# Packed ring positions, moved bias work and residual adds on GpSimd in a six-layer graph network

### What does this kernel compute?

```python
def _sage_layer(x, src, dst, Wl, bl, Wr):
    ssum = segment_sum(x[src], dst); deg = segment_sum(1, dst)
    return (ssum / clip(deg, 1)[:, None]) @ Wl + bl + x @ Wr
def _graph_conv(x, W, b, src, dst, norm_src, norm_dst, act):
    out = segment_sum((x @ W)[src] * norm_src[:, None], dst) * norm_dst[:, None] + b
    return relu(out) if act else out
...
h = relu(_layernorm(x))
x = x + sage3(relu(sage2(relu(sage1(h)))))
h = relu(_layernorm(x))
x = x + gcn3(gcn2(gcn1(h)))        # gcn1 and gcn2 with relu
```

### What was edited?

Three things. (1) The two ring positions of each block are packed into one word when the table is made, and DVE loads one word for each block, then masks and shifts it in registers. (2) The preparation cuts the biases before it makes the keys, and SP places a SAGE layer's bias parts five blocks before the layer's end instead of after it; in SAGE1 and SAGE2 the order of DVE's stages within a step is another. (3) In SAGE3 POOL adds `x` to the rows of odd blocks, DVE to those of even blocks, each kind with a semaphore of its own; statistics move behind the scale, and POOL's gathers are queued 8 blocks ahead of its adds.

```diff
+ring_pair = sb("ring_pair", [1, BLOCKS], I32)
+s_res = [sem("s_res_even"), sem("s_res_odd")]
+def residuals(turn, k):
+    return turn * 2 + (k // 2 + 1)
...
 # SyncE
 def keep_rows(ph, t, k, r, b):
-    sp.wait_ge(s["res_added"], done("res_added", ph, t, k))
+    sp.wait_ge(s_res[k % 2], residuals(t, k))
...
 def store(t, k, r, b, u):
     store_rows(ph, t, k, r, b)
+    if ph in SAGES and isinstance(b, int) and b == BLOCKS - 5:
+        place_bias(ph)
...
 for_ring(sp, stages)
-if ph in SAGES:
-    place_bias(ph)
...
 # GpSimd
+def odd_residual(t, k, r, b, u):
+    if k % 2 == 0:
+        return
+    pool.wait_ge(s["combined"], done("combined", ph, t, k))
+    pool.wait_ge(s_row_in[r], lap_done(ph, u, r))
+    pool.tensor_tensor(row_bufs[r], row_bufs[r], part[k][:, :], ALU.add).then_inc(s_res[1], 1)
-for_ring(pool, [(0, gather)])
+for_ring(pool, [(0, odd_residual), (8, gather)] if ph == SAGE3 else [(0, gather)])
...
 # ScalarE, prod_out
-    act.wait_ge(s["res_added"], before("res_added", ph, t, k))
+    if not (isinstance(t, int) and t == 0):
+        act.wait_ge(s_res[k % 2], residuals(t - 1, k))
...
 # VectorE, preparation
+by_tile = ring_at[:, 0:TILES].rearrange("p (b j) -> p b j", j=PAIR)
+step(dve.tensor_scalar(by_tile[:, :, 1], by_tile[:, :, 1], RING_BITS, None, ALU.logical_shift_left))
+step(dve.tensor_tensor(ring_pair[:, :], by_tile[:, :, 0], by_tile[:, :, 1], ALU.bitwise_or))
...
+cut_bias()
 make_keys()
-cut_bias()
...
 # VectorE, layers
 def load_starts(t, k, r, b, u):
-    blocks = 2 if isinstance(b, int) else RING
-    if (r - first_slot) % blocks == 0 or isinstance(b, int) and b == 0:
-        _, values = nc.values_load_multi_w_load_instructions(
-            ring_at[0:1, bass.ds(b * PAIR, blocks * PAIR)], engines=[dve.engine], ...)
-        for n in range(blocks):
-            ring_starts[(r + n) % RING] = values[n * PAIR:(n + 1) * PAIR]
+    _, (both,) = nc.values_load_multi_w_load_instructions(
+        ring_pair[0:1, bass.ds(b, 1)], engines=[dve.engine], ...)
+    ring_starts[r] = (both & (RINGP - 1), both >> RING_BITS)
...
 def l_residual(t, k, r, b, u):
-    add_residual(ph, t, k, r, u)
+    if k % 2 == 0:
+        add_residual(ph, t, k, r, u)
...
 # SAGE3
-(1, l_add(0)), (3, l_combine), (1, l_add(1)), (2, l_residual), (0, l_invert), (2, l_statistics), (0, l_scale),
+(1, l_add(0)), (3, l_combine), (1, l_add(1)), (0, l_invert), (2, l_residual), (0, l_scale), (2, l_statistics),
 (0, l_shift)]
...
 # SAGE1, SAGE2 (before: onehots, load_starts, fold_margin, split_slots, combine, add_first, add_second)
+stages = [(4, load_starts), (3, fold_margin), (4, add_first), (5, split_slots), (4, add_second), (6, onehots),
+          (0, l_combine)]
```

More of the change, by code:

```diff
@@ L33 @@
 RINGP = RING * P
+RING_BITS = 10
 BEHIND, AHEAD = 2, 3
@@ L53 @@
 assert BLOCKS % UN == 0 and ET % GT == 0 and E % ROW == 0 and TILES * P >= EXTRAS and N < 1 << SRC_BITS and P == 1 << P_BITS
+assert RINGP == 1 << RING_BITS and PAIR == 2
 assert WIN <= 512 and ROW - 1 + P + WIN <= WIDE and RING >= BEHIND + AHEAD + 3
@@ L102 @@
     "combined": (1, SAGES),
-    "res_added": (1, [SAGE3]),
     "out_ready": (1, range(7)),
@@ L822, in _ @@
         def _(dve):
-            credit(dve, ["onehot", "split", "added", "combined", "res_added"])
+            credit(dve, ["onehot", "split", "added", "combined"])
             dve.sem_inc(s_degree_out, UN)
@@ L1164, in add_residual @@
                 dve.wait_ge(s_row_in[r], lap_done(ph, u, r))
-                dve.tensor_tensor(row_bufs[r], row_bufs[r], part[k][:, :], ALU.add).then_inc(s["res_added"], 1)
+                dve.tensor_tensor(row_bufs[r], row_bufs[r], part[k][:, :], ALU.add).then_inc(s_res[k % 2], 1)
             def statistics(ph, t, k, r, u):
@@ L1170, in statistics @@
                 else:
-                    dve.wait_ge(s["res_added"], done("res_added", ph, t, k))
+                    dve.wait_ge(s_res[k % 2], residuals(t, k))
                 for i in range(RPP):
@@ L1255, in layer @@
                 ring_starts = {}
-                first_slot = 7 if ph == SAGE3 else 4
                 def onehots(t, k, r, b, u):
@@ L1271, in load_starts @@
                 def load_starts(t, k, r, b, u):
-                    blocks = 2 if isinstance(b, int) else RING
-                    if (r - first_slot) % blocks == 0 or isinstance(b, int) and b == 0:
-                        _, values = nc.values_load_multi_w_load_instructions(
-                            ring_at[0:1, bass.ds(b * PAIR, blocks * PAIR)], engines=[dve.engine], min_val=0, max_val=RINGP - 1,
-                            skip_runtime_bounds_check_because="the table is masked to the ring's columns when it is made")
-                        for n in range(blocks):
-                            ring_starts[(r + n) % RING] = values[n * PAIR:(n + 1) * PAIR]
+                    _, (both,) = nc.values_load_multi_w_load_instructions(
+                        ring_pair[0:1, bass.ds(b, 1)], engines=[dve.engine], min_val=0, max_val=(RINGP << RING_BITS) - 1,
+                        skip_runtime_bounds_check_because="both halves of the word are masked to the ring's columns when it is made")
+                    ring_starts[r] = (both & (RINGP - 1), both >> RING_BITS)
                 def add_first(t, k, r, b, u):
@@ L1355, in layer @@
                     if ph in SAGES:
[L1356 to L1361, removed]
+                        stages = [(4, load_starts), (3, fold_margin), (4, add_first), (5, split_slots), (4, add_second), (6, onehots),
+                                  (0, l_combine)]
+                    else:
+                        if ph == GCN3:
+                            stages.append((0, l_last_sum))
+                        stages += [(4, add_first), (6, onehots), (4, add_second)]
                 if ph not in SPLIT:
```

### What does the profiler show before the change?

How to read it: one execution, slowest core, us unless ns; L and a number is a source line. 1 busy time by engine, 2 the same in 40 slices (tenths; PEclk the granted TensorE clock), 3 DMA queues, 4 the chain that set the end, 5 groups by cost and what they waited for, 6 DMA issues and landing times.

```text
span 4741.2 us, 130343 instructions
## 1 busy us (share of the span) xinstructions
PE 3878.4 (82%) x25907; PEld 3179.6 (67%) x25907; DVE 3914.1 (83%) x10417; ACT 3352.6 (71%) x9803; POOL 2491.9 (53%) x2380
## 2 busy tenths in 40 slices
PE   0056668999989999988888888599998999888888
PEld 0011117999979999966666666477776777766666
DVE  6999998888878888877877887677886778788888
ACT  0046768899979998967777777577776777666666
POOL 2000005666656666644444444277776777677776
PEclk9995558999999999999999998799999999999999
DMA  2047665666656666657777777678886888799998
GB/s 64 0 155 224 219 225 185 202 201 201 201 164 201 202 202 200 201 174 239 243 238 238 236 236 233 205 243 249 252 248 210 249 248 251 226 296 315 315 312 284
DMA packets 594773, 1041.47 MB, mean 220 GB/s; under 512 B 127956, under 2 KB 129684, under 8 KB 594699
## 3 DMA queue, kind: packets, MB, share of 16 engines
q1 hardware_dynamic: 518283, 883.84, 56.0%
q0 software_dynamic: 76416, 156.83, 14.0%
HBM read 628.11 MB, written 412.67 MB: 220 GB/s over the span
## 4 chain that ended last, share of the span: by engine, by line
DVE 26%; PE 21%; issue 20%; ACT 11%; DVEq 8%; DMA 7%; POOL 3%; ACTq 2%; SPq 1%; POOLq 0%
PE bank L1551 8%; DVE ring L1301 5%; DVEq L1275 4%; DVE bn L1173 4%; DMA slot_rows<-h_b,idx_four 4%; ACT part L677 3%; PE bank L1558 3%; POOL slot_rows L627 3%; DMA slot_rows<-h_a,idx_four 3%; PE bank L1567 3%; DVE onehot L1261 3%; ACT result L701 2%; DVE xt_sb L1037 2%; ACT ring L738 2%; PE bank L1583 2%
## 5 line engine op out<-in xcount | busy, mean ns | idle before, releaser
L627 POOL DMA_INDIRECT slot_rows<-h_a,idx_four x1176 | 1221.9, 1039 | 1612.4 <-issue 1124.6
L627 POOL DMA_INDIRECT slot_rows<-h_b,idx_four x1176 | 1244.6, 1058 | 589.1 <-issue 511.7
L1301 DVE TENSOR_TENSOR ring<-ring,bank 128x368 f32 x2352 | 1250.5, 532 | 294.6 <-ACT ring L738 90.8
L677 ACT ACTIVATE part<-bank,inv_deg 128x128 f32<-128x128 f32 x2352 | 675.0, 376 | 312.1 <-PE bank L1558 288.1
L1261 DVE TENSOR_SCALAR onehot<-cst,slot_place 128x368 fp32r<-128x368 f32 x2352 | 887.6, 419 | 6.9 <-issue 3.7
L1583 PE MATMUL bank<-cst,x_rows 128*128 128x128 f32 x4704 | 719.5, 277 | 85.7 <-DMA x_rows<-h_b 60.1
L1565 PE MATMUL bank<-onehot,slot_hi 128*128 128x368 f32 x1960 | 738.3, 377 | 19.3 <-issue 9.7
L738 ACT COPY ring<-bank 128x512 f32<-128x512 f32 x1176 | 719.2, 612 | 40.0 <-PE bank L1583 40.0
L1551 PEld LDWEIGHTS bank<-w_l,ring 128*128 128x128 f32 x4704 | 622.4, 196 | 127.3 <-issue 91.9
L1551 PE MATMUL bank<-w_l,ring 128*128 128x128 f32 x4704 | 644.2, 281 | 51.2 <-DVE ring L1313 30.3
L1551 PE MATMUL bank<-w_g,ring 128*128 128x128 f32 x4704 | 686.0, 289 | 0.0
(11 more groups left out here) (172 smaller groups left out, 4627.4 us busy)
## 6 DMA issues: line engine op xcount, KB each, us to landing
h_a<-result SPq DMA_DIRECT2D x588, 256.0 KB
x_rows<-h_a SPq DMA_DIRECT2D x588, 256.0 KB
h_b<-result SPq DMA_DIRECT2D x588, 256.0 KB
x_rows<-h_b SPq DMA_DIRECT2D x588, 256.0 KB
res_rows<-x SPq DMA_DIRECT2D x198, 256.0 KB
res_rows<-residual SPq DMA_DIRECT2D x196, 256.0 KB
out<-result SPq DMA_DIRECT2D x195, 256.0 KB
keys<-x SPq DMA_DIRECT2D x192, 256.0 KB, 3.9
```

Source lines behind the costliest of these rows:

```text
L627: pool.indirect_dma_start(slot_rows[k][:, j, :], None, H_IN[ph][:, :], bass.IndirectOffsetOnAxis(ap=idx_four[r // UN][:, k * PAIR + j:k * ...
L677: last_op = act.activation(part[k][:, at], prod[k % 2][:, at], ACT.Copy, scale=factor[:, bass.ds(b * RPP + i, 1)])
L1301: return dve.tensor_tensor(at, at, slot_banks(ph, k)[j][:, 0:WIN].rearrange("d (i p) -> d i p", i=RPP), ALU.add)
```

### How long did it take before?

| | before |
|---|---|
| median of 3 runs | 4746.63 us (4745.7 to 4756.27) |
| profiled execution | 4742.96 us, span 4741.2 us |
| busy, whole span | PE 3878.4, DVE 3914.1, ACT 3352.6, POOL 2491.9 us |
| chain that ended last | DVE 26%, PE 21%, issue 20%, ACT 11%, DVEq 8%, DMA 7% |
| 747 to 1385 us (about SAGE1), 638 us | PE 622.75, DVE 535.79, ACT 569.66 us, PE clock 1.00 |
| 2400 to 2600 us (in SAGE3), 200 us | PE 162.86, DVE 160.26, ACT 148.77, POOL 85.45 us, PE clock 0.91 |

### Did it help?

Run time went down by 4.7%.

The changed kernel takes 4527.19 us (median of 4 runs, 4513.65 to 4530.57), the kernel before beside it 4748.45 us: ratio 0.9526, 95% interval 0.9503 to 0.955, so 221 us or 4.7% less. The profiled execution took 4523.99 us.

What follows compares the result with a forecast made beforehand. The prediction took VectorE (DVE) to decide where the change acts. From 4747 us it subtracted 45 (residual adds), 15 (bias work), 10 (bias transfers), 15 (other layers' loads) and 50 (SAGE3's load): about 4612 us, range 4500 to 4715.

Steps and rivals of the forecast that it cites:

- The load in SAGE3: SAGE3's loop: the 16-word register load holds DVE's queue 5.9 us; half taken, with some exposed new loads, minus 50 us.
- in the other layers: Register loads in the five layers other than SAGE3: one word for each block instead of long loads, minus 15 us.
- The doubt that led to the halving: SAGE3's loop: open whether the 5.9 us belongs to the load or to the loop's return, which stays.
- The straight line from 4 and 16 words: Register loads: 4 words took 0.35 us and 16 took 1.1, so one word costs about 0.16 us.
- DVE's queued work would hide them: DVE's queue: eight one-word loads cost as much queue time as before, in pieces that ops already queued can hide.
- The residual adds: SAGE3: 98 of 196 adds leave DVE, about 0.60 us each, some 59 us; 45 us kept.
- The discount for waits on POOL: SAGE3's residual adds: 59 us cut to 45 for waits for POOL and contention with it.
- Bias work ahead of the keys: Preparation: bias work moved ahead of the window keys fills DVE's 18.2 us wait for gathered windows, minus 15 us.
- Bias transfers at the layers' ends: Layer ends: the bias transfers no longer stand there, minus 10 us.
- The way to the other side: Layers besides SAGE3: eight loads enlarge loop bodies, 5 us more per lap in two layers, about 4900 us; slower 0.08.

### Why was the prediction right on the side and the range, and half its sizes off?

The forecast was 4612 us, range 4500 to 4715; 4527 us was measured. The main cause of the 221 us: in SAGE3's loop, where DVE sets the time, DVE no longer stops 6 us in each lap for a register load of 16 words. Packing the positions and loading one word for each block, by itself, took 100 us off the kernel before (4750.7 to 4650.8), and putting the old load back into the changed kernel cost 102 us (4527.2 to 4628.8), 95 of 99 us in SAGE3 with GCN1 by the profiled executions. It isn't the only large part: the adds on POOL gave 76 us where the load was short, and the moved bias work and stage orders together 78 us alone.

- **The load in SAGE3 ("half of it with some exposed new loads, minus 50") and in the other layers ("minus 15").** 65 forecast, 100 to 102 measured. The mechanism was right. Where the terms were off depends on what else is changed. With the packed load alone SAGE3 with GCN1 gave 52 us, about the 50 forecast for SAGE3, and the other stretches 38 instead of 15; with the rest of the change in place SAGE3 with GCN1 gave 95 and the others 4. So the halved SAGE3 term was right in size only for a kernel in which DVE still has all its other work. The doubt that led to the halving, that the 5.9 us might belong to the loop's return, was wrong: with the load cut into two of 8 words, four blocks apart, no load in the loop took under 2.8 us and the median was 3.12 us. The straight line from 4 and 16 words (0.16 us for one word) was wrong too: a word took 0.30 us at least, 0.46 in the median of SAGE3's loop and up to 1.3. That DVE's queued work would hide them was right in part. The 8 loads of a lap took 4.4 us of queue time in SAGE3 of the changed kernel, and DVE's waits for issue before its ring adds came to 46.5 us in 22.8 laps, 2.0 a lap, while with the old load put back into the changed kernel the same waits came to 115.1 us in 20.3 laps, 5.7 a lap. The lap fell by 4.08 us (37.03 to 32.95), and 23 times that is 94 of the 102 us.
- **The residual adds ("59 us; I keep 45").** Measured 76 with the short loads and 43 with the long one (39 by the ratios). The 0.60 us of one add isn't in the rows, which have 0.68, but in the chain through DVE. The discount for waits on POOL was unneeded: DVE waited for POOL once, for 0.5 us. And 98 adds of 0.60 us aren't all that their removal gives: the lap fell by 3.21 us where four adds are 2.4; DVE's waits for issue fell by 0.6 us a lap beside it and those for PE by 0.3, and PE's granted clock rose from 0.97 to 0.99. With the long load in, the lap fell by 1.51 us only (38.54 to 37.03), and DVE's waits for PE rose from 5.2 to 23.1 us.
- **Bias work ahead of the keys (minus 15).** Near: with this move, the transfers and the stage orders alone the preparation ended 12.9 us sooner and the wait for the windows fell from 18.2 to 4.2 us; in the whole change it was 9.5 us, since the packing steps cost 3 to 4 us of it again (726.6 to 730.3).
- **Bias transfers at the layers' ends (minus 10).** Right in size: from the end of a layer's last dense product to the start of the next layer's first it took 28.0, 28.1 and 49.0 us behind the three SAGE layers before and 24.3, 23.9 and 47.4 after, 9.5 us in all. No run moved the transfers alone. At SAGE3's end they stayed on the chain, behind one another in SP's queue: 12 of 0.64 us and more for the bias parts and 9 of 0.42 to 1.02 us that follow them.
- **What the prediction didn't have: the stage orders.** It gave them nothing. With loads and adds as before, SAGE1's and SAGE2's laps fell from 26.1 to 25.5 us and SAGE3's from 39.71 to 38.54; by about 23 laps each that is 14, 11 and 27 us. By stretch, the profiled execution of that kernel was 13 us shorter in the preparation, 29 in SAGE1 and SAGE2, 27 in SAGE3 with GCN1 and 2 behind them, 71 in all (78 by the medians). In SAGE1 and SAGE2 the packed load alone also reached 25.6 us, and both together gained nothing over one. Why is open: PE was busy for 598.1 of 600 us of SAGE2 in the changed kernel, but only for 587.6 with the packed load alone, and with two unpacked words for each block the lap was shorter still, 25.3 us. Which move within SAGE3's order gives the 1.2 us wasn't tried.
- **The way to the other side (eight loads make the loop bodies too large, about 4900 us).** It didn't happen: no load of one word took over 1.51 us, at the head of a loop or elsewhere, and with the packed loads alone every layer was as fast or faster.

So the forecast gain was 86 us short (135 against 221), and all its misjudged terms were short together: the loads by 37, the adds by 31, and the stage orders by all that they gave. That comes to more than 86, because the parts measured one by one overlap (256 us against 221). Hedges taken on every term at once don't cancel.

A stop of DVE also slows PE for a while. Around one stop in the kernel before (the chain has the load from 2325.65 to 2330.85), busy time of PE, its weight loads, DVE, ACT and POOL, granted clock, DMA share and GB/s:

```profile
2320.00:2326.00 6.00, 6.00 (x45) 5.32 (x44) 5.25 (x18) 6.00 (x19) 2.96 (x3) 1.00 0.80 231
2326.00:2331.00 5.00, 0.59 (x6) 0.35 (x4) 0.00 (x0) 5.00 (x15) 1.02 (x2) 0.84 0.95 277
2331.00:2337.00 6.00, 5.08 (x19) 3.86 (x20) 5.63 (x15) 0.72 (x2) 1.08 (x2) 0.57 0.82 294
2337.00:2345.00 8.00, 8.00 (x58) 6.97 (x57) 7.76 (x26) 6.06 (x19) 4.10 (x4) 1.00 0.45 140
```

DVE does nothing for 5 us, PE runs out of work, and then works the next 6 us at a granted clock of 0.57, most of it at 1.2 GHz in place of 2.4. In 2200 to 2800 us the longest product of one line (ns min/median/max), before and after:

```profile
L1567 PE MATMUL bank<-onehot,slot_rows x488: 472/472/982, 2199.8 to 2798.4; 128*128 128x368 f32 x163
```

```profile
L1583 PE MATMUL bank<-onehot,slot_rows x582: 472/473/577, 2202.0 to 2799.8; 128*128 128x368 f32 x194
```

982 ns is about twice 472; after, no product of the line is that slow. Before, 60 of the line's products in this stretch took over 600 ns, and they are the first four behind each of its 15 stops of DVE, from 1.1 us after the load's end. Where DVE sets the time, what this costs is what DVE then waits for PE: 8.6 us in 2100 to 2850 us before, 23.1 with the old load in the changed kernel, where DVE has fewer adds of its own.

The Trainium skill ("Runtime: NRT & Kernel Launch", Instruction fetch mechanics) gives about 200 ns for each register that a TENSOR_LOAD reads, and speaks of loads from HBM; these read SBUF. The traces differ from that figure on both sides, with 69 ns a word for 16 words in SAGE1 (1.10 us) and 350 to 390 ns a word for 16 and 8 words in SAGE3.

### What carries over to other kernels?

A register load's row in the queue is no busy time, and the wait behind it is put down to whatever semaphore came last: read its duration at the place where it runs, and compare it with the idle time of its engine. Here few words at a time, between long operations, were best: packing two values into a word and unpacking them in registers gave three times what spreading alone did (77 of 102 us). Cutting the long load in two was no step on that way: with two loads of 8 words in a lap the kernel took 26 us more. Count what a change moves around the main item as well: here a mere order of stages was worth some 50 us (14, 11 and 27 by the laps), near the 76 of taking half of an operation off the busiest engine. And price a part with the others in place: the same load change gave 52 us in SAGE3 with GCN1 alone and 95 on top of the rest.

### What did the runs show of the hardware that was not expected?

- The same load of 16 words from the same partition took 1.10 us in SAGE1 and SAGE2, 1.4 us in the GCN layers and 5.9 in SAGE3. In SAGE3 DVE executed nothing during it; in SAGE1 it was busy for half of it, in GCN3 for a quarter. Load on the DMA engines alone doesn't order them: its share was 0.95 in 4200 to 4600 us (GCN3) and 0.75 in SAGE3. What it is in SAGE3 stays open; no run took the transfers or the engines there apart.
- The number of words alone doesn't give a load's time either: two words took 0.52 us at least in all 1176 loads, unrolled ones too, and one word 0.30, while the unrolled 4-word loads of the kernel before took 0.34 us at least. Why is open.
- POOL's add took 1.27 us at best and 1.65 in the median, while DVE's own residual adds kept their 0.68 us. The Trainium skill ("SBUF — State Buffer", Who interferes with whom) says that a DVE instruction with two SBUF inputs contends with a GpSimd one that reads SBUF, and whoever is first holds the port. The trace agrees. 94 of the 98 adds on POOL ran beside one of DVE's residual adds, which has two SBUF inputs and had started first each time; each took 1.13 us (1.125 to 1.144) plus the time for which the two overlapped (0.35 to 0.61 us). The four with little or no such overlap took 1.27 us. DVE's statistics and ring adds, which ran beside the rest of it, didn't add to it.
